# One of three bias and relu pieces of a feed-forward tile on ScalarE instead of VectorE

## What was changed

ScalarE gets one more instruction directly behind its copy, which does bias and relu of the last 128 hidden channels, for all tiles but those of the last pass; VectorE does the first two pieces there. The quantising step waits for both engines. The table of the order of the steps is the same.

```diff
@@ program: semaphores and the number of the last pass
-        up_done up_evacuated biased quantised ...
+        up_done up_evacuated biased relued quantised ...
...
+    LATE_FFN = ffn(1, NIMG - 1)
@@ scalar_steps
                 f(Y16[t % 2][:, :, :], PB[:, 0:NHC, 0:TW], ACT.Copy).then_inc(sem["up_evacuated"], 1)
+                if q < LATE_FFN:
+                    act.wait_ge(sem["up_evacuated"], at(q + 1))
+                    y = Y16[t % 2][:, NHC - 1, :]
+                    f(y, y, ACT.Relu, bias=B1Q[:, g, NHC - 1:NHC]).then_inc(sem["relued"], 1)
             elif name == "quant":
                 g, t = arg
                 q = ffn(g, e if g else b) + t
                 act.wait_ge(sem["biased"], at(q + 1))
+                if q < LATE_FFN:
+                    act.wait_ge(sem["relued"], at(q + 1))
@@ vector_steps
-                for c in range(NHC):
+                for c in range(NHC - 1 if q < LATE_FFN else NHC):
                     last = v.tensor_scalar(Y16[t % 2][:, c, :], Y16[t % 2][:, c, :], B1Q[:, g, c:c + 1], 0.0,
                                            ALU.add, ALU.max)
```

More of the change, by code:

```diff
@@ L776, in program @@
         centered_b mean_squared squared_b varsummed_b seed_b rstd_b rstd_stored_b normed_b normed_f
-        up_done up_evacuated biased quantised down_done down_evacuated down_biased ffn_added
+        up_done up_evacuated biased relued quantised down_done down_evacuated down_biased ffn_added
         conv1_done conv1_evacuated stats_done gn_vector gn_matmul gn_rstd gn_affine g_padded gelu1_done
```

## The computation

```python
def _qlinear(x, W, b):
    y = q_acc(jnp.einsum('bsk,nk->bsn', q_mul(x), q_mul(W)))
    return q_acc(y + q_mul(b))
...
h = jax.nn.relu(_qlinear(x, W1, b1))   # 96 -> 384 channels
y = _qlinear(h, W2, b2)                # 384 -> 96
...
t = t + _L0_ffn_ref(_ln_t(t), L0_ffn_W1, L0_ffn_b1, L0_ffn_W2, L0_ffn_b2)
...
t = t + _L1_ffn_ref(_ln_t(t), L1_ffn_W1, L1_ffn_b1, L1_ffn_W2, L1_ffn_b2)
```

## Baseline

| | before |
|---|---|
| time, median of 3 runs | 855.1 us (853.34 to 855.19) |
| profiled execution: its own time, span of its slowest core | 851.39 us, 849.6 us |
| TensorE matmul busy | 709.8 us (84%) |
| VectorE busy | 640.9 us (75%) |
| ScalarE busy | 527.5 us (62%) |
| chain that ended last: VectorE, TensorE, DMA, ScalarE | 20%, 20%, 13%, 4% |
| its VectorE pieces of bias and relu (L1615) | 2% |
| its ScalarE copies (L1452) and quantising (L1458) | 1%, 1% |

### One profiled run, no edit

The page is one execution under the profiler, slowest core; times in us unless marked ns, Lnnn a source line. Parts: engine busy times, 40 slices in busy tenths (PEclk is TensorE's granted clock), DMA queues, the critical chain, the costliest instruction groups (busy, mean ns, idle before and its releaser), DMA issues.

```text
span 849.6 us, 20591 instructions; the slowest of 8 cores (839.2 to 849.6 us)
## 1 busy us (share of the span) xinstructions
PE 709.8 (84%) x8346; PEld 325.6 (38%) x8346; DVE 640.9 (75%) x1109; ACT 527.5 (62%) x934; POOL 71.1 (8%) x122
## 2 busy tenths in 40 slices
PE   6598938999898899799698898999989987667744
PEld 3132413353454345345353435445434443222322
DVE  6599993999985699998846899999684366552436
ACT  5443541266876446698876745498867558665347
POOL 7600000000000111000000220000002100012000
PEclk9699978999999999999998999999999998869877
DMA  4544324115543475234424672132437312246014
GB/s 95 128 109 101 104 46 90 33 47 143 110 93 72 108 178 136 64 74 103 74 48 112 163 204 71 38 70 55 90 101 196 96 44 45 44 102 152 24 36 137
DMA packets 59170, 79.33 MB, mean 93 GB/s; under 512 B 11178, under 2 KB 57707, under 8 KB 59076
## 3 DMA queue, kind: packets, MB, share of 16 engines
q1 hardware_dynamic: 56084, 74.10, 36.7%
q0 software_dynamic: 2048, 3.27, 1.5%
q10 hardware_dynamic: 944, 0.63, 0.3%
HBM read 35.22 MB, written 9.83 MB: 53 GB/s over the span
## 4 chain that ended last, share of the span: by engine, by line
DVE 20%; PE 20%; DMA 13%; issue 4%; ACT 4%; SPq 3%; POOLq 0%; POOL 0%; DVEq 0%; ACTq 0%
DVE conv L1563 8%; DMA r_b<-rstd_row_b 4%; DMA shifted<-g 4%; PE b_banks L1324 4%; PE bank L1196 3%; PE sums_b L1264 3%; PE b_banks L1114 3%; PE bank L1114 3%; DVE hidden L1615 2%; DMA r_b<-rstd_row_d 1%; ACT hidden L1452 1%; ACT hidden L1458 1%; DVE xn L1607 1%; PE bank L1182 1%; SPq L1061 1%
## 5 line engine op out<-in xcount | busy, mean ns | idle before, releaser
L1563 DVE SCALAR_TENSOR_TENSOR conv<-mid,w_dw,conv 128x1568 f32<-128x1568 f32 x160 | 291.2, 1843 | 1.7
L1452 ACT ACTIVATE hidden<-b_banks 128x1176 f16<-128x1176 f32 x64 | 74.1, 1158 | 25.1 <-PE b_banks L1114 24.4
L1114 PE MATMUL bank<-xc_a,w_exp 128*32 128x392 f32 x672 | 75.1, 526 | 15.2 <-DVE xc_a L1539 10.0
L1196 PE MATMUL bank<-phases_on,w_toeplitz 128*32 128x392 f32 x768 | 74.3, 516 | 15.4 <-DMA phases_on<-phases 15.3
L1114 PE MATMUL bank<-conv,w_proj_gated 128*32 128x392 f32 x720 | 84.0, 501 | 2.6 <-DVE x_and_squares L1587 2.6
L1458 ACT ACTIVATE hidden<-hidden 128x1176 fp8e5<-128x1176 f16 x64 | 76.1, 1191 | 13.9 <-DVE hidden L1615 13.9
L1114 PE MATMUL b_banks<-xn,w_q 128*32 128x392 fp8e5 x768 | 54.6, 366 | 35.3 <-ACT hidden L1452 17.4
L1234 PE MATMUL bank<-conv,w_proj_gated 128*32 128x392 f32 x240 | 83.9, 501 | 0.0
L1324 PE MATMUL b_banks<-shifted,w_combo 128*32 128x392 f32 x768 | 76.9, 505 | 8.0 <-DMA shifted<-g 7.6
L1382 ACT ACTIVATE mid<-bank 128x392 f32<-128x392 f32 x84 | 40.5, 498 | 64.4 <-PE bank L1114 54.5
L1196 PE MATMUL bank<-phases,w_toeplitz 128*32 128x392 f32 x768 | 73.6, 493 | 1.6 <-ACT phases L1390 1.3
(11 more groups left out here) (177 smaller groups left out, 1138.3 us busy)
## 6 DMA issues: line engine op xcount, KB each, us to landing
phases_on<-phases SPq DMA_DIRECT2D x128, 101.5 KB, 2.3
shifted<-g SPq DMA_DIRECT2D x64, 149.6 KB, 3.8
x_in<-in_x SPq DMA_DIRECT2D x64, 147.0 KB, 3.4
shifted<-g SPq DMA_DIRECT2D x32, 199.5 KB, 3.3
x_plus_norm<-x_in SPq DMA_DIRECT2D x32, 147.0 KB, 2.9
r_b<-rstd_row_c SPq DMA_DIRECT2D x32, 147.0 KB, 3.4
r_b<-rstd_row_b SPq DMA_DIRECT2D x32, 147.0 KB, 3.0
r_b<-rstd_row_d SPq DMA_DIRECT2D x32, 147.0 KB, 3.2
```

The lines of the kernel that those rows point to most:

```text
L1114: last = mm(o[j:j + QUAD, :], weights[:, j:j + QUAD], x, start=start, stop=stop)
L1196: last = mm(ring[bank][32 * p:32 * p + 32, 0:TW], TWZ[:, (3 * g + dx) * 2 + r % 2, :], phase_rows(EB if r < 2 else FB, p, QH, dx), start=( ...
L1452: f(Y16[t % 2][:, :, :], PB[:, 0:NHC, 0:TW], ACT.Copy).then_inc(sem["up_evacuated"], 1)
L1563: v.scalar_tensor_tensor(out=acc, in0=src, scalar=WDW[:, k, j:j + 1], in1=acc, op0=ALU.mult, op1=ALU.add).then_inc(convolved, 1)
```

## On the chip

The edit cost 2.0% of the run time.

| | before | after |
|---|---|---|
| time, median of 6 runs each | 853.38 us (847.98 to 855.19) | 868.36 us (865.19 to 873.86) |
| ratio, 95% interval | | 1.0198 (1.0162 to 1.0233) |
| profiled execution: its own time, span of its slowest core | 851.39, 849.6 us | 865.19, 863.4 us |
| mean span of the 8 cores of that execution | 843.6 us | 859.6 us |
| mean granted clock of the slowest core | 0.940 | 0.932 |

The account below looks back on a forecast made before the run. Whichever engine is full in a stretch was taken as the bound: VectorE's relief about -4 us (3, plus 1 in passes between), ScalarE's gapless stretch +3.4 us, sum -0.6 us, so 854.5 us, range 849 to 860 us.

Parts of the forecast that it names:

- VectorE loses 14 us of work, and 4 us of that come back as time: In 56 of 64 tiles VectorE loses 0.26 us each, 14 us; its full stretches can give 4.2 us at most.
- In the two stretches where VectorE is full: 195 to 240 and 540 to 590 us: 16 pieces less gain at most 4.2 us, about 3 us counted given TensorE.
- ScalarE's piece costs 498 ns, 28 us in all: One added instruction of 392 columns in 56 tiles, taken from its nearest row: 498 ns each, 28 us more for ScalarE.
- Where ScalarE runs without a gap in 676 to 718 us: 676 to 718 us: eight tiles at 0.5 us each, up to 4 us lost, 3 to 3.5 us counted.
- The piece would end at the time of VectorE's two: Per tile, the piece directly behind the copy ends about with VectorE's two (0.52 us); latency shrinks 0.2 us at best.
- The way to the slower side: Where TensorE is nearly full: delayed SiLU copies lose the 3 us, the 4 us are paid, 859 us; slower 0.36 overall.

## Afterwards

### Why the prediction was wrong

Predicted were 854.5 us, no difference that matters, in a range to 860 us; measured were 868.36 us. **The main cause is ScalarE's added time in order.** Each of the 56 tiles costs ScalarE 0.67 to 0.68 us more, and ScalarE executes its steps in a fixed order in long runs almost without a gap, which feed TensorE and VectorE. The kernels that show it are compared by the mean span of the cores whose granted clock was at least 0.93. With only that time added, and VectorE's work as before, the kernel was 18.2 us slower (858.2 against 840.0 us, margin 2.6). With VectorE relieved and nothing given to ScalarE it was 4.3 us faster (margin 1.5). 18.2 - 4.3 = 13.9 us, and the change itself measured 14.1 us by the same measure (857.7 against 843.6 us) and 15.0 us by its medians, 1.0198 by its ratio.

Below, a pass is a run of eight feed-forward tiles (one image in one layer); there are eight, 0 to 7 in order of time.

- *VectorE loses 14 us of work, and 4 us of that come back as time.* Its busy time fell by 11 us, and the kernel without the third piece gained 4.3 us. This step held, for a ScalarE whose work stays the same.
- *In the two stretches where VectorE is full, ScalarE has 10 of 45 to 50 us to spare, so only VectorE's gain counts: 3 us faster.* This is the step that failed. It took the idle time of a stretch as room for the new instructions. In 540 to 590 us 8.5 of its 10.1 us lay outside the eight feed-forward tiles of a pass: among them, from 548.70 to 582.20 us, ScalarE was busy for 31.84 of 33.50 us, as full as VectorE (32.98), and eight new instructions need 5.4 us. The pass grew by 4.7 us as a mean over the cores. In 195 to 240 us there was room, 9.7 us idle in the pass of 53.0 us, in waits for a matmul or for VectorE's pieces. Between these waits each relu moves all behind it by 0.68 us, and a later wait takes back only part: that pass grew by 3.2 us. VectorE's busy time fell from 43.97 to 40.25 of 45 us and from 48.66 to 43.08 of 50 us, since its work came late; in one place it waited 2.60 us in place of 0.43 us for the sums of squares that ScalarE makes. With the change made only in passes 0, 3 and 4, which hold these stretches, the kernel was 6.3 us slower (margin 1.4), where 3 us faster had been reckoned.
- *ScalarE's piece costs 498 ns, 28 us in all.* The term was too small as well: 56 x 0.68 = 38 us. The piece took 622 ns against the 498 ns of a plain copy from PSUM. A row of an instruction that also reads a bias for each partition (96x392, 580 ns) would have been nearer. And where others start some 0.1 us before the one ahead has ended, it starts 0.03 us behind the end of its own copy, since it waits for it. The Trainium skill, page "ScalarE: Activation LUTs", section "What ACT_TABLE_LOAD costs", gives 280 ns + 0.833 ns for each column with a bias read by pointer, 186 ns + 0.833 ns with immediate scale and bias, and an overlap of about 93 ns back to back. By its figures I estimate 607 and 513 ns at 392 columns; the traces agree within about 3% (622 and 497 ns), and on an overlap of 0.09 us between the relu and what follows (0.62 us long, the next one 0.53 us after its start).
- *Where ScalarE runs without a gap in 676 to 718 us, eight tiles cost up to 4 us.* The mechanism held: in that pass, where ScalarE was busy for 24.48 of 24.90 us, the delay of the profiled core grew from 5.7 us to 10.4 us, and the mean over the cores from 8.7 to 13.3 us. But the forecast confined it to one stretch. Passes 0, 1, 3 and 6 grew by 3 to 5 us each as well and pass 4 by 2 us, and only pass 2 gave some back (7.8 to 3.7 us).
- *The piece would end at the time of VectorE's two, so a tile's latency doesn't grow.* Near enough, 0.65 us behind the copy against an estimated 0.52, and of no use: quantising waited 13.9 us for VectorE before and 6.3 us after, but it started later.
- *The way to the slower side: ScalarE's extra 0.5 us delays the SiLU copies that TensorE waits for where it is nearly full; 859 us.* The way was right, though not the only one. On the profiled core TensorE's matmuls waited 10.4 us for the SiLU copies that free its banks, 6.1 before, and 34.0 us for the copies and the quantising of the hidden tile, 28.8 before; VectorE's wait for the copy of the hidden tile grew most, from 19.3 to 32.7 us. The size was off, as the gain of the full stretches was only cancelled and no loss put there.

Putting the relu directly ahead of quantising changed nothing (14.9 us slower than the kernel before, margin 2.5), so the place behind the copy isn't the cause. With two banks copied and the third read straight from PSUM, which costs ScalarE 0.14 us a tile in place of 0.68, the kernel was 2.9 us slower (margin 1.9), with the same relief of VectorE. So neither the hand-off nor the number of instructions makes the 15 us.

Open ends. At the rate of the kernel in which only ScalarE's time was added (18.2 us for 56 x 0.67 = 37 us, about half) the version from PSUM should show 4 - 4.3 = no change. The 3 us between, if they are real, stay open: the rate need not be constant, and TensorE waits there for two instructions. Why pass 2 recovers 4 us was not isolated; with the third piece dropped it gained 2 us. The clock can carry a part that was not separated: the same 8346 matmuls were busy for 714.8 us after and 709.8 us before on the profiled cores, at a granted clock of 0.932 against 0.940. If all of that time came out as time of the kernel, it would be 5 of the 15 us. In the kernel with ScalarE's time alone the cores compared had a mean clock of 0.936 against 0.942, which by my estimate goes with 2 to 3 of the 18.2 us. Whether the lower clock follows from the waits of TensorE or comes beside them was not tested.

### What to carry to other kernels

An engine's idle time in a stretch is not a budget. First cut the stretch down to the instructions among which the new work will stand: ScalarE was busy for 80% of 540 to 590 us, and for 95% of the part in which its new instructions came. Then ask where the remaining gaps lie, and whether work added ahead of a gapless run is handed on to those it feeds: where ScalarE was busy for 82% of a pass, 5.4 us of added time still made it 3.2 us longer. Over the whole kernel about half of ScalarE's added time came out as time (18.2 of 37 us). Before work goes from one engine to another, compare what it costs on both, start to start: here VectorE gave 0.23 to 0.26 us away and ScalarE paid 0.68 us, for a wait on its own last instruction and a bias read among it.

### What the runs showed of the hardware

A ScalarE instruction over 128x392 took 622 ns with a bias for each partition, from a 16-bit or an 8-bit tile in SBUF alike; from PSUM it took 582 ns at the median and a plain copy from PSUM 497 ns. Where it waited for the instruction directly ahead of it on the same engine it started 0.03 us behind its end, and the quantising that waited for a relu directly ahead 0.08 us behind; others overlap by about 0.1 us. The slots of table loads were the same 15 before and after, 1283 ns each, so relu brought no new one here.
